# Shared expert's 24 steps written out, one portion of routing work or one weight unit behind each of DVE's products

## The chip, the cores and the metric

The kernel runs on one core of one Trainium2 chip. The metric is the device time of one launch, in microseconds (us).

## The reference, cut to what matters

One layer of a graph network on 1250 nodes with 512 features: layer norm, a GNN part (sum over edges, two 512x512 products), a linear attention part, a residual, then a feed-forward part with a shared expert and eight routed experts, of which each node takes two. The change lies in the shared expert and in the routing:

```python
h_shared = _swiglu(flat @ shared_in_w.T)            # 1250x512 by 512x2048, silu(a) * b -> 1250x1024
out_shared = h_shared @ shared_out_w.T + shared_out_b
g_idx = jnp.argmax(flat @ group_gate_w.T + group_bias, axis=-1)
e_probs = jax.nn.softmax(e_sel, axis=-1)            # over the 4 experts of the chosen group
topv, topi = jax.lax.top_k(e_probs, K)              # K = 2
topv = topv / (topv.sum(-1, keepdims=True) + 1e-08)
h_expert = _swiglu(flat @ expert_in_w.T)
for e in range(E):
    routed = routed + comb[:, e:e + 1] * (h_expert @ expert_out_weight[e].T)
```

## The kernel before, in words

The program is written out engine by engine; semaphores alone order the engines among themselves, and each engine takes its instructions in the order written. Every matrix is held as the sum of two float16 halves (hi and lo), and `product` (L1301's helper) multiplies hi by hi, hi by lo and lo by hi. A **weight unit** is a 128x2048 float32 piece: SP loads it into one of the two halves of `stage`, ACT writes its hi half (`split_hi`, L460), DVE its lo half (`split_lo`, L769), and only then does SP load the unit after next into that half. Units U_EXP to U_EXP + 7 are the first eight of the routed experts' output weights.

Order of the work: layer norm, adjacency matrix and attention, GNN products, second layer norm with the gates' logits and the routed experts' hidden rows (`norm2`, stored to DRAM as `hid`), then **the shared expert's first product in 24 steps** (`sin`), its second product in 10 tiles (`sout`), and last the routed experts on 27 tiles of 128 gathered rows (`routed`).

A step n of the 24 (n = 6u + 3*m2 + c: 8 blocks of 128 hidden features by 3 column ranges of 417 or 416 nodes) runs like this. PE makes 24 matmuls into the PSUM pair of banks 2c and 2c + 1, so that there are three pairs and step n + 3 takes the pair of step n again. ACT takes silu of the first bank (L673, `sil_s`), DVE multiplies by the second (L1221, `h_s`), ACT writes the hi half (L676, `hsh`) and POOL the lo half (L396, `hsl`). What couples the engines are these waits:

```python
pe.wait_ge(si_mul, 6 * u + n - 2)     # PE, step n: DVE's product of step n - 3 is done
act.wait_ge(si_mul, 6 * u + n + 1)    # ACT: between silu and hi half of a step, DVE's product of that step
dve.wait_ge(si_lo, 6 * u + n - 1)     # DVE, step n: POOL's lo half of step n - 2
```

Between its products DVE also does the **routing**: choice of group (`choose_group`), choice of two experts (`choose_experts`), running counts (`count_choices`), places in the experts' tiles (`place_choices`, `slot_rows`, `slot_columns`) and the tables of rows and weights (`slot_tables`). PE takes part three times: rank sums (L1547 to L1549) once the counts stand (`rank_in`), slot sums (L1557) once the one-hot tables stand (`hots_ok`), and the transposed counts (L1566) once the tables are read (`slots_ok`). ACT takes one exponential (L681) for the softmax and copies the counts (L696). Seven weight units are split in the same stage, in pairs: ACT two hi halves, then DVE two lo halves.

Of the kernel before, what the change touches and what calls it, by code (L numbers as in the profile page):

```python
# [12 lines left out]
ACT = mybir.ActivationFunctionType  # L13
# [5 lines left out]
P = 125  # L19
T = N_NODES // P  # L20
KB = D // 128
HB = HID // 128
EXPERTS, GROUPS, PER_GROUP = 8, 2, 4
# [20 lines left out]
JW = 32  # L44
# [14 lines left out]
S_H = 2.0 ** 4  # L59
# [21 lines left out]
def gps_layer(nc, d, out, hid_dram):  # L81
# [6 lines left out]
    with ExitStack() as ctx:  # L88
# [366 lines left out]
        def _(act):  # L455
            def split_hi(u, slot, half=None):

                half = u % 2 if half is None else half
                act.wait_ge(stage_in, 16 * (u + 1))
                act.activation(wslots[:, slot, 0, :], stage[:, half, :], ACT.Copy, scale=S_W).then_inc(w_hi, 1)  # L460
# [201 lines left out]

            def expert_units(u, n):
                for q in range(n):
                    split_hi(2 * u + (U_EXP + q), 2 * u + q, (U_EXP + q) % 2)

            def sin(u, m2, c):
# [26 lines left out]
            act.wait_ge(cnt_ps, 1)  # L694
            for g, n in ((0, 8), (1, 2)):
                act.activation(cntT[0:EXPERTS, g * 8 * P:(g * 8 + n) * P].rearrange("p (t c) -> p t c", c=P),  # L696
                               ps16[0:EXPERTS, 6 + g, 0:n * 128].rearrange("p (t c) -> p t c", c=128)[:, :, 0:P],
                               ACT.Copy, scale=S_H).then_inc(cnt_ok, 1)
            for n in range(1, 6):
                sin(3, n // 3, n % 3)  # L700

# [54 lines left out]
        def _(dve):  # L756
# [314 lines left out]
            def plane(k, n=EXPERTS):  # L1071
                return rt[:, k, :, 0:n]
# [32 lines left out]
            def choose_experts():  # L1105
# [7 lines left out]
                link(dve.scalar_tensor_tensor(out=plane(6, pg), in0=plane(3, pg), scalar=-2.0, in1=plane(2, pg),  # L1113
                                              op0=ALU.mult, op1=ALU.add))
                choose(plane(6, pg), second, plane(4, pg))
                link(dve.tensor_tensor(total, best, second, ALU.add))
# [13 lines left out]
            def count_choices():  # L1130

                link(dve.memset(before[:, 0, :], 0.0))
                for t in range(T):
                    link(dve.tensor_tensor(before[:, t + 1, :], before[:, t, :], mask16[:, t, :], ALU.add))
                dve.nop().then_inc(rank_in, 1)
                dve.memset(cntT[:, :], S_H)
                link(dve.tensor_scalar(thr[:, :], iop[0:P, 0:JW + 1], 128.0, None, ALU.mult))
                dve.nop().then_inc(const2_ok, 1)

            def place_choices():  # L1140
# [21 lines left out]
                dve.tensor_copy(eidt[:, :], eids[:, 0:JW]).then_inc(eid_ok, 1)  # L1162

                link(dve.tensor_scalar(rt[:, 8, 4, :], start_e, 128.0, None, ALU.mult))
                link(dve.tensor_tensor(plane(6), ps[0:P, 6, 0:T * EXPERTS].rearrange("p (t e) -> p t e", t=T),
# [5 lines left out]
            def slot_rows():  # L1171
# [4 lines left out]
                link(dve.tensor_reduce(j_f, ge16[:, :, 1:], AX.X, ALU.add))  # L1176
                link(dve.scalar_tensor_tensor(out=p_f, in0=j_f, scalar=-128.0, in1=slot_f, op0=ALU.mult, op1=ALU.add))
                dve.tensor_tensor(hot_p[:, :, :],
                                  iop[0:P, :].rearrange("p (n j) -> p n j", n=1).broadcast_to((P, 2 * T, 128)),
                                  p_f.rearrange("p (n j) -> p n j", j=1).broadcast_to((P, 2 * T, 128)), ALU.is_equal)  # L1180

            def slot_columns():
# [3 lines left out]
                link(dve.tensor_copy(c16[:, :], tk[:, 4, :]))  # L1186
                link(dve.tensor_tensor(lo_f, tk[:, 4, :], c16[:, :], ALU.subtract))

                def spread(ap):
# [20 lines left out]

            def expert_units(u, n):
                for q in range(n):
                    split_lo(2 * u + (U_EXP + q), 2 * u + q, (U_EXP + q) % 2)

            def sin(u, m2, c):
# [26 lines left out]
            for c in range(3):  # L1242
                sin(1, 1, c)
            expert_units(2, 2)
            sin(2, 0, 0)
            slot_tables()
            for n in range(1, 6):
                sin(2, n // 3, n % 3)
            expert_units(3, 1)
            for n in range(6):  # L1250
                sin(3, n // 3, n % 3)
            for u in range(7, 2 * EXPERTS - LATE):
# [39 lines left out]
        def _(pe):  # L1292
# [248 lines left out]

            for n in range(6):
                sin(0, n // 3, n % 3)
            sin(1, 0, 0)

            pe.wait_ge(rank_in, 1)
            pe.matmul(ps[0:P, 6, 0:T * EXPERTS], ones[0:P, 0:P], before[:, 0:T, :], start=True, stop=False)  # L1547
            pe.matmul(ps[0:P, 6, 0:T * EXPERTS], tri[0:P, 0:P], mask16[:, :, :], start=False, stop=True)
            pe.matmul(ps[0:P, 6, 128:128 + EXPERTS], ones[0:P, 0:P], before[:, T, :], start=True, stop=True)\  # L1549
              .then_inc(rank_ps, 1)  # L1550
            for n in range(1, 6):
                sin(1, n // 3, n % 3)
            sin(2, 0, 0)

            pe.wait_ge(hots_ok, 1)
            for n in range(2 * T):
                ins = pe.matmul(ps[:, 7, 0:4 * JW], hot_p[:, n, :], hot_j[:, n, :, :], start=n == 0,  # L1557
                                stop=n == 2 * T - 1)
            ins.then_inc(slot_ps, 1)
            for n in range(1, 6):  # L1560
                sin(2, n // 3, n % 3)
            sin(3, 0, 0)

            pe.wait_ge(slots_ok, 1)
            for t in range(T):
                ins = pe.transpose(ps16[0:EXPERTS, 6 + t // 8, (t % 8) * 128:(t % 8) * 128 + P], mask16[:, t, :],  # L1566
                                   ident[0:P, 0:P])
            ins.then_inc(cnt_ps, 1)
            for n in range(1, 6):
                sin(3, n // 3, n % 3)  # L1570

# [122 lines left out]
```

## Time and profile before

| | us |
|---|---|
| median of 3 runs | 746.09 (744.95 to 747.46) |
| the profiled execution, its own time | 741.12 |
| its span in the trace | 739.4 |
| mean granted clock of TensorE over the span | 0.982 |

The trace is of one execution. Each row names an engine (PE for TensorE's matmuls, PEld for its weight loads, DVE, ACT, POOL, SP), the line of the kernel, the tiles written and read, and in brackets the idle time of that engine before the row with what ended it.

### The profile page before, as it was taken

The page shows a single profiled execution, that of the slowest core. Times are in us where ns is not written, and L with a number is a line of the kernel's source. Part 1 is how long each engine was busy: PE and PEld are TensorE (multiplying, and loading weights), DVE is VectorE, ACT ScalarE, POOL GpSimd, SP SyncE. Part 2 cuts the span into 40 slices and gives each one's busy share as a digit, 9 for nine tenths or more (in the row PEclk, how much of TensorE's full clock was granted, in tenths as well). Part 3 has the DMA queues.
Part 4 walks back from the last instruction along what each step waited for, and adds up shares of the span by engine and source line. Part 5 has one row for each costly group of instructions (what it writes and reads, how often), then busy time and mean ns, then how long its engine had stood idle before and what let it go on. Part 6 is the DMA issues. An engine that isn't in the chain of part 4 may idle for free.

```text
span 739.4 us, 12214 instructions
## 1 busy us (share of the span) xinstructions
PE 682.3 (92%) x3930; PEld 412.1 (56%) x3931; DVE 310.0 (42%) x695; ACT 297.0 (40%) x433; POOL 177.9 (24%) x206
## 2 busy tenths in 40 slices
PE   0599999998999899999999799999999899999993
PEld 0377676675555566666665345556555445555551
DVE  6798647446655445334313695212113342111110
ACT  4386565420556455455443424321004453222220
POOL 2000000049000011111111212223002656454441
PEclk9999999999999999999999999999999999999998
DMA  9221000001534122010010332115112996666653
GB/s 237 89 64 52 1 2 1 1 15 47 182 114 171 57 85 86 31 52 30 28 55 29 114 113 82 41 51 185 56 42 81 268 272 158 129 128 129 128 101 41
DMA packets 17741, 65.55 MB, mean 89 GB/s; under 512 B 2345, under 2 KB 2685, under 8 KB 13737
## 3 DMA queue, kind: packets, MB, share of 16 engines
q1 hardware_dynamic: 6911, 35.38, 14.5%
q0 software_dynamic: 7776, 21.24, 13.4%
q10 hardware_dynamic: 3018, 8.46, 3.4%
q8 instruction: 22, 0.36, 0.2%
q14 instruction: 14, 0.11, 0.1%
HBM read 49.79 MB, written 15.28 MB: 88 GB/s over the span
## 4 chain that ended last, share of the span: by engine, by line
PE 57%; issue 18%; DVE 11%; POOL 5%; DMA 4%; ACT 4%; DVEq 0%; POOLq 0%; SPq 0%; ACTq 0%
PE ps L1301 44%; PE ps L1386 4%; PE ps L1441 3%; DVE wslots L769 3%; PE ps L1581 3%; POOL he L382 2%; DMA got<-hid,gcur 2%; ACT wslots L460 2%; POOL x_sb L368 1%; PE ps L1326 1%; DMA hid<-he 1%; PE ps L1597 1%; POOL out L427 1%; DVE st L806 1%; DVE h_s L1221 1%
## 5 line engine op out<-in xcount | busy, mean ns | idle before, releaser
L1301 PE MATMUL ps<-wslots,heT 128*128 x648 | 144.9, 380 | 0.7 <-ACT heT L721 0.5
L1301 PE MATMUL ps<-fT,wslots 128*128 128x417 f16 (+1 forms) x576 | 104.7, 343 | 5.7 <-DVE h_s L1221 5.7
L1301 PE MATMUL ps<-wslots,fT 128*125 128x512 f16 x480 | 108.6, 384 | 0.5 <-DVE fT L1059 0.3
L1301 PEld LDWEIGHTS ps<-wslots,heT 128*128 128x128 f16 x648 | 63.1, 98 | 71.5 <-issue 2.1
L769 DVE SCALAR_TENSOR_TENSOR wslots<-stage,wslots 128x2048 f16<-128x2048 f32 (+1 forms) x31 | 72.0, 2332 | 58.1 <-ACT wslots L460 58.0
L1301 PEld LDWEIGHTS ps<-fT,wslots 128*128 128x128 f16 x576 | 55.9, 98 | 53.4 <-DVE h_s L1221 7.8
L1301 PEld LDWEIGHTS ps<-wslots,fT 128*125 (+1 forms) x480 | 65.2, 138 | 36.6 <-issue 1.4
L1301 PE MATMUL ps<-wslots,xnT 128*125 128x512 f16 x240 | 59.3, 399 | 13.1 <-DVE wslots L769 12.0
L382 POOL TENSOR_TENSOR he<-h,he 125x512 f16<-125x512 f32 x20 | 23.1, 1155 | 180.2 <-ACT he L632 180.2
L460 ACT ACTIVATE wslots<-stage 128x2048 f16<-128x2048 f32 (+1 forms) x31 | 58.6, 1904 | 17.4 <-DMA stage<-weights 14.9
L427 POOL DMA_INDIRECT out<-y,scur x27 | 46.8, 1732 | 58.4 <-ACT y L739 35.2
L1271 DVE COPY heT<-ps 128x1024 f16<-128x1024 f16 x27 | 18.6, 689 | 97.2 <-PE ps L1581 97.2
L721 ACT ACTIVATE heT<-ps 128x1024 f16<-128x1024 f16 x27 | 27.6, 1023 | 65.0 <-PE ps L1581 50.0
L739 ACT ACTIVATE y<-ps,wsl 128x512 f32<-128x512 f32 x27 | 18.5, 686 | 85.2 <-PE ps L1301 85.1
L1301 PEld LDWEIGHTS ps<-wslots,xnT 128*125 128x125 f16 x240 | 32.7, 143 | 31.8 <-issue 9.0
L1301 PE MATMUL ps<-wslots,hsh 128*125 128x512 f16 x160 | 48.1, 382 | 0.0
L1441 PE MATMUL ps<-adjT,xn 125*128 125x417 f16 (+1 forms) x240 | 44.9, 343 | 1.4 <-DVE h1T L1009 0.7
L928 DVE TENSOR_SCALAR hot_key<-key_id,key 128x250 f16<-128x250 f16 (+1 forms) x200 | 45.4, 302 | 0.0
L396 POOL TENSOR_TENSOR hsl<-h_s,hsh 128x417 f32 (+1 forms) x24 | 22.6, 942 | 88.3 <-ACT hsh L676 88.3
L360 POOL TENSOR_TENSOR adjT<-adjT,ident 125x125 f16<-125x125 f16 x10 | 5.6, 561 | 137.4 <-ACT adjT L527 137.4
L413 POOL DMA_INDIRECT got<-hid,gcur x27 | 30.4, 1124 | 22.3 <-POOL gcur L410 21.5
L410 POOL COPY gcur<-gidx 128x1 uint32 (+1 forms) x27 | 22.3, 825 | 54.9 <-PE ps L1581 54.9
(235 smaller groups left out, 870.0 us busy)
## 6 DMA issues: line engine op xcount, KB each, us to landing
stage<-weights SPq DMA_DIRECT2D x31, 1024.0 KB, 4.9
hid<-he ACTq DMA_DIRECT2D x10, 500.0 KB
out<-acc ACTq DMA_DIRECT2D x10, 250.0 KB
x_sb<-x SPq DMA_DIRECT2D x2, 896.0 KB
out<-pad ACTq DMA_DIRECT2D x2, 256.0 KB, 2.2
x_sb<-x SPq DMA_DIRECT2D x1, 448.0 KB
got<-hid,gcur POOLq DMA_INDIRECT x27, 5.0
out<-y,scur POOLq DMA_INDIRECT x27, 4.9
```

What stands on the lines that cost most here:

```text
L382: pool.tensor_tensor(he[:, b, 1, j * 512:(j + 1) * 512], h32[:, j, :], he[:, b, 0, j * 512:(j + 1) * 512], ALU.subtract).then_inc(ei_lo, 1)
L396: pool.tensor_tensor(hsl[:, 2 * u + m2, at:at + w], h32_s[:, n % 2, 0:w], hsh[:, 2 * u + m2, at:at + w], ALU.subtract).then_inc(si_lo, 1)
L410: pool.tensor_copy(gcur[:, b:b + 1], gidx[:, bass.ds(j, 1)]).then_inc(idx_ok, 1)
L413: pool.indirect_dma_start(out=got[:, b, :], out_offset=None, in_=hid_dram[:, :], in_offset=bass.IndirectOffsetOnAxis(ap=gcur[:, b:b + 1], ...
L427: pool.indirect_dma_start(out=out[:, :], out_offset=bass.IndirectOffsetOnAxis(ap=scur[:, b:b + 1], axis=0), in_=y[:, b, :], in_offset=None ...
L460: act.activation(wslots[:, slot, 0, :], stage[:, half, :], ACT.Copy, scale=S_W).then_inc(w_hi, 1)
L721: act.activation(heT[b][:, 0, :, :], ps16[:, 4 + 2 * b, :].rearrange("p (h n) -> p h n", h=HB), ACT.Copy).then_inc(ht_hi, 1)
L769: dve.scalar_tensor_tensor(out=wslots[:, slot, 1, :], in0=stage[:, half, :], scalar=S_W, in1=wslots[:, slot, 0, :], op0=ALU.mult, op1=ALU. ...
L928: ins = dve.tensor_scalar(hot_key[:, place, at:at + w], key_id[:, lo:lo + w], float(p * 2 * KW), key[:, bass.ds(chunk + q, 1)], ALU.add, A ...
L1301: ins = pe.matmul(out_ap, left(lh, k), right(rh, k), start=start and k + lh + rh == 0, stop=stop and k == blocks - 1 and lh == 1)
L1386: ins = pe.matmul(ps[:, bank, lo:lo + w], hot_row[:, place, :, q], hot_key[:, place, at:at + w], start=False, stop=True, skip_group_check= ...
L1441: ins = pe.matmul(ps[:, banks[c], 0:w], xn[:, h, s, m * 128:(m + 1) * 128], adjT[:, s, at:at + w], start=s + h == 0, stop=s == T - 1 and h ...
```

## The change

ACT's loop over u is written out. The experts' units are no longer split in pairs: each of the seven hi halves follows a step of its own on ACT (after steps 2, 4, 8, 10, 13, 16 and 18), each lo half a step of its own on DVE (after 4, 6, 10, 12, 15, 18 and 20). The routing functions are cut into more pieces (`choose_second` off `choose_experts`, `thresholds` off `count_choices`, `place_slots` off `place_choices`, `row_hots` off `slot_rows`, `column_hots` off `slot_columns`), with at most one lot of them behind one product. PE makes the rank sums after step 7 (before: 6), the slot sums after 16 (before: 12) and the transposed counts after 19 (before: 18). ACT takes the exponential after step 1 (before: 0) and the copy of the counts after 20 (before: 18). No arithmetic is added or taken away.

```diff
 # ScalarE (act)
-            sin(0, 0, 0)
-
-            act.wait_ge(sel_ok, 1)
-            act.activation(rt[:, 2, :, 0:PER_GROUP], rt[:, 1, :, 0:PER_GROUP], ACT.Exp).then_inc(sel_exp, 1)
-            sin(0, 0, 1)
-            sin(0, 0, 2)
-            expert_units(0, 2)
-            for c in range(3):
-                sin(0, 1, c)
-            with act.Fori(1, 3) as u:
-                expert_units(u, 2)
-                for n in range(6):
-                    sin(u, n // 3, n % 3)
-            expert_units(3, 1)
-            sin(3, 0, 0)
...
+            HI_AFTER = {2: 0, 4: 1, 8: 2, 10: 3, 13: 4, 16: 5, 18: 6}
+            for n in range(24):
+                sin(n // 6, n % 6 // 3, n % 3)
+                if n == 1:
+                    act.wait_ge(sel_ok, 1)
+                    act.activation(rt[:, 2, :, 0:PER_GROUP], rt[:, 1, :, 0:PER_GROUP], ACT.Exp).then_inc(sel_exp, 1)
+                if n in HI_AFTER:
+                    split_hi(U_EXP + HI_AFTER[n], HI_AFTER[n])
+                if n == 20:
+                    act.wait_ge(cnt_ps, 1)
...
 # VectorE (dve)
-            sin(0, 0, 0)
+            sin_steps(0, 1)
             choose_group()
-            sin(0, 0, 1)
+            sin_steps(1, 3)
             choose_experts()
-            sin(0, 0, 2)
-            expert_units(0, 2)
-            sin(0, 1, 0)
+            sin_steps(3, 4)
+            choose_second()
+            sin_steps(4, 5)
+            low_unit(0)
+            sin_steps(5, 6)
             count_choices()
-            sin(0, 1, 1)
-            sin(0, 1, 2)
-            expert_units(1, 2)
-            sin(1, 0, 0)
+            sin_steps(6, 7)
+            low_unit(1)
+            sin_steps(7, 8)
+            thresholds()
+            sin_steps(8, 9)
             place_choices()
-            sin(1, 0, 1)
+            sin_steps(9, 10)
+            place_slots()
             slot_rows()
-            sin(1, 0, 2)
+            sin_steps(10, 11)
+            low_unit(2)
+            sin_steps(11, 12)
+            row_hots()
+            sin_steps(12, 13)
+            low_unit(3)
+            sin_steps(13, 14)
             slot_columns()
...
+            sin_steps(14, 15)
+            column_hots()
+            sin_steps(15, 16)
+            low_unit(4)
+            sin_steps(16, 18)
             slot_tables()
...
+            sin_steps(18, 19)
+            low_unit(5)
+            sin_steps(19, 21)
+            low_unit(6)
+            sin_steps(21, 24)
...
 # TensorE (pe)
+            for n in range(24):
+                sin(n // 6, n % 6 // 3, n % 3)
+                if n == 7:
+                    ranks()
+                if n == 16:
+                    slot_sums()
+                if n == 19:
+                    count_columns()
```

How the instructions stand now, at two places. **DVE, products of steps 2 to 6, before** (`h_s` is the product of a step, `wslots<-stage` the lo half of a unit, L1132 to L1137 `count_choices`, L1128 the end of `choose_experts`):

```order
L1128 TENSOR_TENSOR mask_100<-oh_102 125x80
L1221 SCALAR_TENSOR_TENSOR h_s<-ps,sil_s 128x416
L769 SCALAR_TENSOR_TENSOR wslots<-stage,wslots 128x2048 x2
L1221 SCALAR_TENSOR_TENSOR h_s<-ps,sil_s 128x417
L1132 MEMSET before 125x4
L1134 TENSOR_TENSOR before<-before,mask_100 125x8 x10
L1136 MEMSET cntT 9x1250
L1137 TENSOR_SCALAR thr<-iop 125x33
L1221 SCALAR_TENSOR_TENSOR h_s<-ps,sil_s 128x417
L1221 SCALAR_TENSOR_TENSOR h_s<-ps,sil_s 128x416
L769 SCALAR_TENSOR_TENSOR wslots<-stage,wslots 128x2048 x2
L1221 SCALAR_TENSOR_TENSOR h_s<-ps,sil_s 128x417
```

And DVE, products of steps 4 to 8, **after the change** (L1118 is the end of the choice of experts, L1218 is the product, L756 the lo half):

```order
L1118 TENSOR_TENSOR mask_100<-oh_102 125x80
L1218 SCALAR_TENSOR_TENSOR h_s<-ps,sil_s 128x417
L756 SCALAR_TENSOR_TENSOR wslots<-stage,wslots 128x2048
L1218 SCALAR_TENSOR_TENSOR h_s<-ps,sil_s 128x416
L1122 MEMSET before 125x4
L1124 TENSOR_TENSOR before<-before,mask_100 125x8 x10
L1218 SCALAR_TENSOR_TENSOR h_s<-ps,sil_s 128x417
L756 SCALAR_TENSOR_TENSOR wslots<-stage,wslots 128x2048
L1218 SCALAR_TENSOR_TENSOR h_s<-ps,sil_s 128x417
L1129 MEMSET cntT 9x1250
L1130 TENSOR_SCALAR thr<-iop 125x33
L1218 SCALAR_TENSOR_TENSOR h_s<-ps,sil_s 128x416
```

The first pair of lo halves stood between the products of steps 2 and 3, with the choice of both experts ahead of the product of step 2; now one lo half stands behind the product of step 4 and one behind that of step 6, with the running counts between, and the thresholds (L1129, L1130) two products behind the counts.

**PE, steps 5 to 13, before** (24 matmuls are a step; a step of 416 columns ends each round of three):

```order
L1301 MATMUL ps<-fT,wslots 128x416 x24
L1301 MATMUL ps<-fT,wslots 128x417 x24
L1547 MATMUL ps<-before,ones 125x80
L1548 MATMUL ps<-mask_100,tri 125x80
L1549 MATMUL ps<-before,ones 125x8
L1301 MATMUL ps<-fT,wslots 128x417 x24
L1301 MATMUL ps<-fT,wslots 128x416 x24
L1301 MATMUL ps<-fT,wslots 128x417 x48
L1301 MATMUL ps<-fT,wslots 128x416 x24
L1301 MATMUL ps<-fT,wslots 128x417 x24
L1557 MATMUL ps<-hot_j,hot_p 128x128 x20
L1301 MATMUL ps<-fT,wslots 128x417 x24
```

And PE from step 5 on, **after the change**:

```order
L1316 MATMUL ps<-fT,wslots 128x416 x24
L1316 MATMUL ps<-fT,wslots 128x417 x48
L1559 MATMUL ps<-before,ones 125x80
L1560 MATMUL ps<-mask_100,tri 125x80
L1561 MATMUL ps<-before,ones 125x8
L1316 MATMUL ps<-fT,wslots 128x416 x24
L1316 MATMUL ps<-fT,wslots 128x417 x48
L1316 MATMUL ps<-fT,wslots 128x416 x24
L1316 MATMUL ps<-fT,wslots 128x417 x48
L1316 MATMUL ps<-fT,wslots 128x416 x24
L1316 MATMUL ps<-fT,wslots 128x417 x48
L1567 MATMUL ps<-hot_j,hot_p 128x128 x20
```

The rank sums moved one step back, from behind the first step of a round to behind the second, and the slot sums from behind step 12 to behind step 16; the matmuls themselves are the same.

## Rows read from the trace of the kernel before

**Rows 1.** the page: busy time of each engine, share of the span, instructions

```profile
PE 682.3 (92%) x3930; PEld 412.1 (56%) x3931; DVE 310.0 (42%) x695; ACT 297.0 (40%) x433; POOL 177.9 (24%) x206
```

**Rows 2.** windows over the stage of 24 steps; its header names the columns

```profile
core 0: us, PE busy (x) PEld busy (x) DVE busy (x) ACT busy (x) POOL busy (x), PEclk, DMA share, GB/s
...
416.30:420.60 4.30, 4.26 (x16) 2.01 (x17) 3.51 (x12) 0.96 (x2) 0.98 (x1) 0.65 0.54 189
...
451.10:498.50 47.40, 47.40 (x277) 26.00 (x274) 14.09 (x20) 16.66 (x27) 10.38 (x11) 1.00 0.20 67
```

**Rows 3.** who waited for DVE's products (L1221), in us and times

```profile
  PE ps L1301: 5.7, 5
```

**Rows 4.** timeline of PE: start, length, line, tiles, count [idle before]

```profile
386.59 21.39 PE L1301 MATMUL ps<-fT,wslots 128*128 128x417 f16 x120
408.93 4.40 PE L1301 MATMUL ps<-fT,wslots 128*128 128x416 f16 x24 [0.96 <-DVE h_s L1221]
416.34 5.86 PE L1301 MATMUL ps<-fT,wslots 128*128 128x417 f16 x24 [3.02 <-DVE h_s L1221]
422.04 0.20 PE L1547 MATMUL ps<-before,ones 125*125 125x80 f16 x1
...
449.89 1.33 PE L1557 MATMUL ps<-hot_j,hot_p 125*128 125x128 f16 x20
451.06 25.61 PE L1301 MATMUL ps<-fT,wslots 128*128 128x417 f16 x144
476.60 0.71 PE L1566 MATMUL ps<-ident,mask 125*8 125x125 f16 x10
477.25 21.38 PE L1301 MATMUL ps<-fT,wslots 128*128 128x417 f16 x120
498.55 0.64 PE L1597 MATMUL ps<-bias,cntT 9*125 9x512 f16 x2
```

**Rows 5.** timeline of DVE in the same stage

```profile
402.23 0.16 DVE L1107 TENSOR_SCALAR rt<-iop 125x4 f32<-125x4 f32 x1
...
405.04 0.20 DVE L1086 TENSOR_REDUCE rt<-rt 125x10 f32<-125x40 f32 x1
...
408.28 0.59 DVE L1221 SCALAR_TENSOR_TENSOR h_s<-ps,sil_s 128x416 f32<-128x416 f32 x1
411.29 4.49 DVE L769 SCALAR_TENSOR_TENSOR wslots<-stage,wslots 128x2048 f16<-128x2048 f32 x2 [2.42 <-ACT wslots L460]
...
416.34 2.72 DVE L1134 TENSOR_TENSOR before<-before,mask 125x8 f16<-125x8 f16 x10
...
433.26 0.15 DVE L1164 TENSOR_SCALAR rt<-rt 125x8 f32<-125x8 f32 x1
...
435.33 0.84 DVE L1172 TENSOR_TENSOR ge<-tk,thr 125x660 f16<-125x660 f32 x1
...
437.27 2.83 DVE L1178 TENSOR_TENSOR hot_p<-iop,tk 125x2560 f16<-125x2560 f32 x1
```

**Rows 6.** timeline of ACT: first silu, table load, exponential, first pair of units

```profile
396.19 0.52 ACT L673 ACTIVATE sil_s<-ps 128x417 f32<-128x417 f32 x1 [7.42 <-DMA hid<-he]
...
397.95 1.28 ACT L681 ACT_TABLE_LOAD   x1
399.62 0.24 ACT L681 ACTIVATE rt<-rt 125x40 f32<-125x40 f32 x1 [0.39 <-DVE rt L1103]
...
409.36 3.69 ACT L460 ACTIVATE wslots<-stage 128x2048 f16<-128x2048 f32 x2
```

**Rows 7.** timeline: POOL and DVE side by side near 398 us

```profile
398.15 0.92 POOL L396 TENSOR_TENSOR hsl<-h_s,hsh 128x417 f32 x1 [7.55 <-ACT hsh L676]
398.18 0.94 DVE L1101 TENSOR_TENSOR rt<-rt 125x40 f32<-125x40 f32 x1
```

**Rows 8.** the page's DMA issues: size of one and us to landing

```profile
stage<-weights SPq DMA_DIRECT2D x31, 1024.0 KB, 4.9
```

**Rows 9.** timeline of PE later, its longest wait after this stage

```profile
579.89 1.86 PE L1581 MATMUL ps<-ident,got 128*128 128x128 f16 x16 [2.46 <-DMA got<-hid,gcur]
```

More of the change, by code:

```diff
@@ L660, in _ @@
             act.wait_ge(hid_out, 16 * T)
-            def expert_units(u, n):
-                for q in range(n):
-                    split_hi(2 * u + (U_EXP + q), 2 * u + q, (U_EXP + q) % 2)
             def sin(u, m2, c):
@@ L676, in sin @@
                 act.activation(hsh[:, 2 * u + m2, at:at + w], h32_s[:, n % 2, 0:w], ACT.Copy).then_inc(si_hi, 1)
-            sin(0, 0, 0)
-            act.wait_ge(sel_ok, 1)
-            act.activation(rt[:, 2, :, 0:PER_GROUP], rt[:, 1, :, 0:PER_GROUP], ACT.Exp).then_inc(sel_exp, 1)
-            sin(0, 0, 1)
-            sin(0, 0, 2)
-            expert_units(0, 2)
-            for c in range(3):
-                sin(0, 1, c)
-            with act.Fori(1, 3) as u:
-                expert_units(u, 2)
-                for n in range(6):
-                    sin(u, n // 3, n % 3)
-            expert_units(3, 1)
-            sin(3, 0, 0)
[L694 to L700, printed above, removed]
+            HI_AFTER = {2: 0, 4: 1, 8: 2, 10: 3, 13: 4, 16: 5, 18: 6}
[8 more added lines that the diff above has]
+                    act.wait_ge(cnt_ps, 1)
+                    for g, count in ((0, 8), (1, 2)):
+                        act.activation(cntT[0:EXPERTS, g * 8 * P:(g * 8 + count) * P].rearrange("p (t c) -> p t c", c=P),
+                                       ps16[0:EXPERTS, 6 + g, 0:count * 128].rearrange("p (t c) -> p t c", c=128)[:, :, 0:P],
+                                       ACT.Copy, scale=S_H).then_inc(cnt_ok, 1)
             act.wait_ge(pad_ok, 1)
@@ L1135, in count_choices, with thresholds @@
                 dve.nop().then_inc(rank_in, 1)
+            def thresholds():
                 dve.memset(cntT[:, :], S_H)
@@ L1162, in place_choices, with place_slots @@
                 dve.tensor_copy(eidt[:, :], eids[:, 0:JW]).then_inc(eid_ok, 1)
+            def place_slots():
+                start_e = rt[:, 8, 2, :]
                 link(dve.tensor_scalar(rt[:, 8, 4, :], start_e, 128.0, None, ALU.mult))
@@ L1223, in sin, with sin_steps, low_unit @@
                                          op0=ALU.mult, op1=ALU.mult).then_inc(si_mul, 1)
-            sin(0, 0, 0)
+            def sin_steps(lo, hi):
+                for n in range(lo, hi):
+                    sin(n // 6, n % 6 // 3, n % 3)
+            def low_unit(j):
+                split_lo(U_EXP + j, j)
+            sin_steps(0, 1)
             choose_group()
-            sin(0, 0, 1)
+            sin_steps(1, 3)
             choose_experts()
-            sin(0, 0, 2)
-            expert_units(0, 2)
-            sin(0, 1, 0)
-            count_choices()
-            sin(0, 1, 1)
-            sin(0, 1, 2)
-            expert_units(1, 2)
-            sin(1, 0, 0)
+            sin_steps(3, 4)
[3 more added lines that the diff above has]
+            sin_steps(5, 6)
+            count_choices()
+            sin_steps(6, 7)
[3 more added lines that the diff above has]
+            sin_steps(8, 9)
             place_choices()
-            sin(1, 0, 1)
+            sin_steps(9, 10)
+            place_slots()
             slot_rows()
-            sin(1, 0, 2)
-            slot_columns()
[L1242 to L1245, printed above, removed]
-            slot_tables()
[L1247 to L1251, printed above, removed]
+            sin_steps(10, 11)
[5 more added lines that the diff above has]
+            sin_steps(13, 14)
+            slot_columns()
+            sin_steps(14, 15)
[3 more added lines that the diff above has]
+            sin_steps(16, 18)
+            slot_tables()
+            sin_steps(18, 19)
[3 more added lines that the diff above has]
+            sin_steps(21, 24)
             for u in range(7, 2 * EXPERTS - LATE):
@@ L1540, in sin @@
                 ins.then_inc(si_ps, 1)
[L1542 to L1570, printed above, removed]
+            def ranks():
+                pe.wait_ge(rank_in, 1)
+                pe.matmul(ps[0:P, 6, 0:T * EXPERTS], ones[0:P, 0:P], before[:, 0:T, :], start=True, stop=False)
+                pe.matmul(ps[0:P, 6, 0:T * EXPERTS], tri[0:P, 0:P], mask16[:, :, :], start=False, stop=True)
+                pe.matmul(ps[0:P, 6, 128:128 + EXPERTS], ones[0:P, 0:P], before[:, T, :], start=True, stop=True)\
+                  .then_inc(rank_ps, 1)
@@ new lines, in slot_sums, with count_columns @@
+            def slot_sums():
+                pe.wait_ge(hots_ok, 1)
+                for n in range(2 * T):
+                    ins = pe.matmul(ps[:, 7, 0:4 * JW], hot_p[:, n, :], hot_j[:, n, :, :], start=n == 0,
+                                    stop=n == 2 * T - 1)
+                ins.then_inc(slot_ps, 1)
+            def count_columns():
+                pe.wait_ge(slots_ok, 1)
+                for t in range(T):
+                    ins = pe.transpose(ps16[0:EXPERTS, 6 + t // 8, (t % 8) * 128:(t % 8) * 128 + P], mask16[:, t, :],
+                                       ident[0:P, 0:P])
+                ins.then_inc(cnt_ps, 1)
```

7 lines of the change are left out of this document (4 added, 3 removed).

## The prediction

> **What bounds the kernel now.** I read the page first: TensorE is busy for 682.3 us, 92% of the span, DVE for 310 [rows 1]. The kernel as a whole is bound by PE, so a change on DVE and ACT can only give what PE idles for in this stage, and what its clock loses there.
>
> The second view is who waits for DVE's products: PE five times, 5.7 us in all [rows 3]. The third is PE's timeline [rows 4]. Step 5 starts at 408.93 after 0.96 us of idle time, step 6 at 416.34 after 3.02; the other three waits (steps 10, 11 and 12) share the 1.7 us that are left. The fourth is the windows: from 416.30 to 420.60, right behind the long wait, the granted clock is 0.65, a mix of the 1.2 and 2.4 GHz levels, though PE is busy all the time; from 451.10 on it is 1.00 [rows 2].
>
> The cause stands in DVE's timeline [rows 5]. From 402.23 to 408.28 DVE chooses both experts (6.05 us) while the product of step 2 waits. Then come ACT's pair of hi halves, 3.69 us [rows 6], and DVE's pair of lo halves, 4.49 us, before the product of step 3. A product may be some 7 us late before PE feels it: PE needs it three steps on, and a step takes 4.257 us (six of them from 451.06 to 476.60) [rows 4]. Choice and pair together take 6.05 + 3.69 + 4.49 = 14.2 us in a row, with few products between.
>
> **What the stage takes without a stall.** It runs from 386.59 to 498.55, 111.96 us [rows 4]. Bare: 24 x 4.257 = 102.2 us, the slot sums 451.06 - 449.89 = 1.17, the transposed counts 477.25 - 476.60 = 0.65, the rank sums about 0.2 (the row of 0.20 at 422.04; they overlap, so I take 0.15). Sum 104.1 us. So there are **7.8 us** to be had: 5.7 of idle time and 2.1 that the low clock and the restarts cost.
>
> **Part by part.**
>
> *Units split singly.* No work is added: seven hi halves at 3.69/2 = 1.85 us and seven lo halves at 4.49/2 = 2.25 us, before and after. The 2.42 us in which DVE waited for ACT ahead of a pair [rows 5] go, since each hi half now stands two steps ahead of its lo half; that costs nothing off DVE's own path. On ACT a hi half, a silu (0.52) and a hi half of the step (about as long) are 2.9 us of a 4.257 us step.
>
> *Routing cut in pieces.* The longest lots behind one product are now: second choice, 408.28 - 405.04 = 3.24 us; the places, 434.8 - 433.26 = 1.5 (read off the start of the next product, 0.5 before the row at 435.33) plus the rows up to 437.27, 1.94, together 3.5; counts 2.85; one-hots by row 2.83; first choice 405.04 - 402.23 = 2.8; a unit 2.3 [rows 5]. With a product of 0.59 the fullest step holds 4.1 us, below 4.257. DVE never falls further back than it is.
>
> *Is it in time at the start?* I work it through by those durations. ACT can't begin before 396.19, when the hidden rows are stored [rows 6]. Product 0 ends at 397.3; PE wants its banks at 386.59 + 3 x 4.257 = 399.4: 2.0 us early. The choice of group lets the exponential start at 399.6, so it ends there [rows 6], and product 1 at 400.2. Its hi half (0.55), two table loads of 1.28 and the exponential's 0.24 [rows 6] bring ACT to 403.6, silu 2 to 404.1 and product 2 to 404.7; wanted at 407.9, 3.2 early. First choice, then product 3 ends at 408.3 (wanted 412.1), second choice, product 4 at 412.1 to 412.8 (wanted 416.4), unit, product 5 at 416.3 (wanted 420.6), counts to 419.3, product 6 at 420.4 (wanted 424.9), unit, product 7 at 423.3. From product 8 on the pieces fit and DVE waits for PE. No product is late; the smallest margin is the old one of step 0.
>
> *PE's three inserts.* Rank sums wait for the counts: ready at 419.3, PE gets there at 386.59 + 8 x 4.257 = 420.6, **1.4 us of margin, the tightest new place**. Behind that wait stand steps 8 and on, and DVE's `place_choices`. Slot sums: one-hots done about 3.7 us after step 14, reached 8.5 us after it. Counts: tables read 2.6 us after step 17, reached 8.5 us after it. ACT copies the counts after step 20, with nothing but `sout` waiting. All nothing.
>
> *POOL and DVE.* POOL's lo half of step 0 starts at 398.15 for 0.92 us, and a DVE operation of 125x40 elements that begins 0.03 us later takes 0.94, where its neighbours of that size take 0.20 [rows 7]: the two exclude each other. So each lot can grow by up to 0.7 us a step, some of which is in the durations above; the split choice can meet POOL twice, and I let product 4 slip to 412.8 for it. Nearest row to the other side: a lo half of a unit that has begun can hold POOL off for at most its 2.25 us, and POOL's result is wanted two steps (8.5 us) on. Nothing.
> The Trainium skill (SBUF — State Buffer, "SBUF: two separate sides") calls this a lock on a shared port pair, held for the whole instruction, between DVE with two SBUF inputs and a GpSimd operation that reads SBUF. By that rule, which speaks against putting units and portions right behind products, every one of the 24 steps would charge DVE up to 0.92 us; read strictly, the fullest step would hold 5.0 us and slip by 0.8.
>
> *SP's loads.* A unit takes 4.9 us to land [rows 8] and starts when the lo half two units back is done. Tightest are units 4 and 6: lo half of unit 2 ends 3.6 us after step 10, hi half of unit 4 is due after step 13, 10.5 us later by my steps. Nothing. The load of unit 8 leaves some 9 us before the stage's end instead of 20, and is wanted 60 us later.
>
> *Afterwards.* All that follows (`sout`, gathers, late units, scatters) is started by PE, by the last products or by each other, nothing by a fixed time; so I let the whole stage's gain pass on.
>
> **Sum.** 741.12 - 7.8 = 733.3 us for the profiled execution. It lies 4.97 us below the median of the three runs; nothing says where, so the same gain goes off the median: 746.09 - 7.8 = **738.3 us**.
>
> **Rivals.**
> 1. *Lateness comes back elsewhere* (12%): DVE's collisions with POOL add up ahead of the counts, PE waits at the rank sums or at a product, 1 to 3 us. For it: the 1.4 us margin and rows 7; against: the margins of 3 us and more behind. Gain 4.8 to 6.8, 739.3 to 741.3 us.
> 2. *The clock loss is not always there* (8%). The 2.1 us belong to one 3.02 us wait of one execution; the wait of 0.96 us before it shows no such fall. If timed runs lose no clock at it, only 5.7 us go: 740.4 us; if they lose it at all five waits, 4 x 1.4 = 5.6 more are gained: 732.7. (1.4 us: step 6 took 420.6 + 1.4 up to the rank sums at 422.04, against 4.257.) The Trainium skill (TensorE: Matmul & The Clock Gate, "What's actually happening") says that the point at which the clock changes varies from one case to the next; the trace shows one wait with a fall behind it and one without.
> 3. *Given back later* (5%): the routed part waits for a gather, 2.46 us at the most [rows 9], and if its gathers or unit loads came no earlier, all 7.8 would turn up there. Against: each of those starts is counted from the end of this stage. 746.1 us.
> 4. *Slower* (3%): ACT now takes a hi half in its own order in front of a silu, so a late unit holds all of ACT up, then DVE, then PE. It decides once a load lands 10.5 + 7 = 17.5 us after its issue instead of 4.9, and makes the kernel slower by over 0.3% when units 4 and 6 lose 10 us together, at some 22.5 us each: 748.5 us. Nothing in rows 8 points there; SP's queue has nothing else to carry in this stage.
> That the change doesn't do what it says is excluded by the order of instructions.
>
> **The numbers.** My case holds 72%. A measurement can tell 0.3% of 746.09, 2.2 us: faster is below 743.9. Cases 1 and 2 are faster too, 0.92 in all; case 3 is the same, 0.05; case 4 slower, 0.03. The range runs from 735.0 (the gain with the clock lost at two or three waits, and the low end of a spread of 1.3 us around the median) to 742.3 (case 1's 741.3 plus 1.0 of spread); what is left out are cases 3 and 4 and the last of case 2.
>
> **What would show it.** In the profile after: no PE wait on `h_s`, or under 0.5 us; granted clock 1.00 all through the stage; from the first matmul on 417 columns to the first bias matmul 104 us instead of 112; DVE's idle time before a unit's lo half gone; steps after the rank sums in line at 4.26 us. A wait in front of the rank sums would show rival 1, waits of `wslots` on `stage` rival 4, a longer stretch from the end of the stage to the last scatter than 740 - 498.55 = 241 us rival 3. The prediction is wrong if the stage stays over 108 us, or if it shortens and the total doesn't.

## The result, and the profile after

The changed kernel took 735.41 us (median of 4 executions, 733.37 to 735.78), the kernel before 745.52 (4 executions, 744.78 to 747.46). The ratio is 0.9855, with a 95% interval of 0.9839 to 0.9872: 10.8 us faster by that ratio, and 10.1 us between the two medians. Two more comparisons of the same two kernels are among the experiments. One execution of the kernel before, of 1036.15 us at a mean granted clock of 0.659, is in a slow state that no other execution shows, and is left out of every median. The profiled execution took 735.21 us, its span is 733.5.

The page, its span, the engines' busy time and POOL's lo halves (columns as in [rows 1], then busy us, mean ns, idle us before):

```profile
span 733.5 us, 12177 instructions
...
PE 679.4 (93%) x3930; PEld 411.4 (56%) x3931; DVE 312.3 (43%) x695; ACT 297.6 (41%) x433; POOL 188.4 (26%) x206
...
L396 POOL TENSOR_TENSOR hsl<-h_s,hsh 128x417 f32 (+1 forms) x24 | 34.0, 1417 | 68.8 <-ACT hsh L672 68.8
```

The same group of the page of the kernel before:

```profile
L396 POOL TENSOR_TENSOR hsl<-h_s,hsh 128x417 f32 (+1 forms) x24 | 22.6, 942 | 88.3 <-ACT hsh L676 88.3
```

PE has 3 us less of busy time with as many matmuls; in the stage it is 103.93 us against 106.24. The second profile of the kernel before (below) shows that the low clock is only about half of these 2.3 us. POOL's 24 lo halves, the same work, grew from 942 to 1417 ns each.

The timeline of PE through the stage, to be laid beside [rows 4]:

```profile
387.78 34.11 PE L1316 MATMUL ps<-fT,wslots 128*128 128x417 f16 x192
421.72 0.20 PE L1559 MATMUL ps<-before,ones 125*125 125x80 f16 x1
...
474.01 0.71 PE L1574 MATMUL ps<-ident,mask 125*8 125x125 f16 x10
474.66 17.12 PE L1316 MATMUL ps<-fT,wslots 128*128 128x416 f16 x96
491.71 0.64 PE L1612 MATMUL ps<-bias,cntT 9*125 9x512 f16 x2
```

192 matmuls now stand in one piece where [rows 4] show two waits. From the first matmul on 417 columns to the first bias matmul it is 491.71 - 387.78 = 103.93 us, against 111.96: **8.0 us less, in the stage alone**. The window over it, beside [rows 2]:

```profile
core 0: us, PE busy (x) PEld busy (x) DVE busy (x) ACT busy (x) POOL busy (x), PEclk, DMA share, GB/s
387.78:491.71 103.93, 103.93 (x611) 57.74 (x609) 56.41 (x110) 41.82 (x60) 34.77 (x26) 1.00 0.23 77
```

PE is busy for all of it, at the full granted clock. Who waited for DVE's products, beside [rows 3] and the row on ACT of the same view of before:

```profile
  ACT sil_s L669: 44.6, 18
...
who waited for it (us, times):
  ACT hsh L672: 22.7, 24
```

```profile
  ACT hsh L676: 43.0, 24
```

PE and its weight loads are gone from the list, and ACT waits 22.7 us for products, 43.0 before.

The timeline of all engines around the product of step 4 and the counts, some rows of it:

```profile
413.28 0.59 DVE L1218 SCALAR_TENSOR_TENSOR h_s<-ps,sil_s 128x417 f32<-128x417 f32 x1
413.79 2.28 DVE L756 SCALAR_TENSOR_TENSOR wslots<-stage,wslots 128x2048 f16<-128x2048 f32 x1
...
414.64 2.21 POOL L396 TENSOR_TENSOR hsl<-h_s,hsh 128x417 f32 x1 [3.52 <-ACT hsh L672]
...
416.69 0.59 DVE L1218 SCALAR_TENSOR_TENSOR h_s<-ps,sil_s 128x416 f32<-128x416 f32 x1 [0.62 <-ACT sil_s L669]
...
417.34 2.65 DVE L1124 TENSOR_TENSOR before<-before,mask 125x8 f16<-125x8 f16 x10
...
420.21 0.59 DVE L1218 SCALAR_TENSOR_TENSOR h_s<-ps,sil_s 128x417 f32<-128x417 f32 x1 [0.22 <-DVE before L1124]
...
421.72 0.20 PE L1559 MATMUL ps<-before,ones 125*125 125x80 f16 x1
```

Three readings. The product of step 4 ends at 413.87, 26.09 us after the stage's start; worked out ahead were 412.8 - 386.59 = 26.2. The counts end at 419.99 and PE reaches the rank sums at 421.72: a margin of 1.7 us where 1.4 were worked out. And POOL's lo half, behind DVE's lo half of a unit, takes 2.21 us and ends at 416.85, 0.8 us after DVE's unit (413.79 + 2.28 = 416.07); alone it takes 0.92 [rows 7], about as if it began when DVE let go.

### The profile page after: what moved, and what is told of

The parts are those of the page before. It is cut to its first block, busy times and chain, and to the rows that moved or that the text cites. A ratio compares the mean times of both kernels' runs of the same rounds, so it can differ in the third digit from the quotient of the medians.

```text
span 733.5 us, 12177 instructions
## 1 busy us (share of the span) xinstructions
PE 679.4 (93%) x3930; PEld 411.4 (56%) x3931; DVE 312.3 (43%) x695; ACT 297.6 (41%) x433; POOL 188.4 (26%) x206
## 4 chain that ended last, share of the span: by engine, by line
PE 79%; DVE 7%; DMA 4%; ACT 3%; issue 3%; POOL 2%; DVEq 0%; POOLq 0%; SPq 0%; ACTq 0%
PE ps L1316 65%; PE ps L1401 4%; PE ps L1456 3%; PE ps L1596 2%; DVE wslots L756 2%; DMA stage<-weights 2%; POOL x_sb L368 1%; ACT wslots L460 1%; PE ps L1341 1%; DMA got<-hid,gcur 1%; PE ps L1498 1%; PE ps L1612 1%; DVE st L793 1%; PE ps L1489 1%; PE ps L1353 0%
## 5 line engine op out<-in xcount | busy, mean ns | idle before, releaser
L1316 PE MATMUL ps<-fT,wslots 128*128 128x417 f16 (+1 forms) x576 | 102.4, 340 | 0.0
L756 DVE SCALAR_TENSOR_TENSOR wslots<-stage,wslots 128x2048 f16<-128x2048 f32 (+1 forms) x31 | 72.1, 2330 | 50.6 <-ACT wslots L460 50.5
L396 POOL TENSOR_TENSOR hsl<-h_s,hsh 128x417 f32 (+1 forms) x24 | 34.0, 1417 | 68.8 <-ACT hsh L672 68.8
```

The costliest lines, as they stand in the source:

```text
L396: pool.tensor_tensor(hsl[:, 2 * u + m2, at:at + w], h32_s[:, n % 2, 0:w], hsh[:, 2 * u + m2, at:at + w], ALU.subtract).then_inc(si_lo, 1)
L756: dve.scalar_tensor_tensor(out=wslots[:, slot, 1, :], in0=stage[:, half, :], scalar=S_W, in1=wslots[:, slot, 0, :], op0=ALU.mult, op1=ALU. ...
L1316: ins = pe.matmul(out_ap, left(lh, k), right(rh, k), start=start and k + lh + rh == 0, stop=stop and k == blocks - 1 and lh == 1)
```

## The experiments

"Stage" is always the time from the first matmul on 417 columns to the first bias matmul, in the profile of that kernel.

**The kernel before, unchanged (before_again).** No edit.

> The kernel before, unchanged, profiled a second time: the first profile (741.12 us) lies 4.4 us under the median of its timed runs, while that of the changed kernel (735.21) lies on its median. Theory A (the waits on DVE's products cost more in most executions than in the one profiled): this stretch from the first matmul on 417 columns to the first bias matmul takes 113.5 to 117 us instead of 111.96, with more low clock behind the waits. Theory B (the first profile was short elsewhere): the stage stays at 111.5 to 112.5 us and the rest of the span is 629.5 us or more instead of 627.4. With A the total is above 743 through the stage, with B through the rest.

Measured: 746.73 us, span 745.0. PE's timeline:

```profile
388.57 21.39 PE L1301 MATMUL ps<-fT,wslots 128*128 128x417 f16 x120
410.87 4.40 PE L1301 MATMUL ps<-fT,wslots 128*128 128x416 f16 x24 [0.92 <-DVE h_s L1221]
418.28 4.41 PE L1301 MATMUL ps<-fT,wslots 128*128 128x417 f16 x24 [3.02 <-DVE h_s L1221]
...
423.46 8.65 PE L1301 MATMUL ps<-fT,wslots 128*128 128x417 f16 x48 [0.64 <-DVE h_s L1221]
432.49 4.41 PE L1301 MATMUL ps<-fT,wslots 128*128 128x417 f16 x24 [0.37 <-DVE h_s L1221]
437.40 4.43 PE L1301 MATMUL ps<-fT,wslots 128*128 128x417 f16 x24 [0.50 <-DVE h_s L1221]
...
500.48 0.64 PE L1597 MATMUL ps<-bias,cntT 9*125 9x512 f16 x2
```

The window behind the long wait (columns: us, busy time of PE, PEld, DVE, ACT, POOL, then PEclk, DMA share, GB/s):

```profile
418.28:422.50 4.22, 4.22 (x24) 2.38 (x25) 3.48 (x12) 0.93 (x2) 0.99 (x1) 1.00 0.53 186
```

And PE's waits after the stage, one row of the waits (total, times, longest):

```profile
PE ps L1581 <- DMA got<-hid,gcur: 6.4, 4, 2.2
```

The stage is 500.48 - 388.57 = 111.91 us: theory A falls. The rest of the span is 633.1 us against 627.4 in the first profile: theory B holds, the first profile was short outside the stage. Of these 5.7 us, 2.0 lie ahead of the stage (it starts at 388.57, not 386.59) and 3.7 behind it, where PE waits 3.0 us more for gathers. There is more in it. The long wait is 3.02 us again, but the clock behind it is 1.00 here and was 0.65 in [rows 2]; step 6 starts 29.71 us into the stage here and 29.75 there, and ends 1.4 us sooner. That gains nothing: PE then waits 0.64 and 0.37 us more, and step 10 starts 48.83 us into the stage here, 48.88 there. DVE's chain sets the pace, and what a full clock gives PE, PE spends waiting for DVE. The windows over the whole stage, first profile and second:

```profile
386.59:498.55 111.96, 106.24 (x610) 57.77 (x608) 54.01 (x110) 41.03 (x60) 23.37 (x26) 0.98 0.21 72
388.57:500.48 111.91, 105.13 (x611) 57.32 (x609) 53.98 (x110) 41.04 (x60) 23.43 (x26) 1.00 0.21 72
```

With no fall of the clock PE is still busy for 105.13 us, 1.2 more than the 103.93 of the changed kernel. It waits seven times, so each interruption costs about 0.17 us besides the wait itself. That splits the 8.0 us of the stage into 6.8 of idle time and 1.2 of restarts here, and into 5.7 of idle time, about 0.85 of restarts and 1.45 of low clock (step 6 took 5.86 us and not 4.41) in the first profile.

**Units split singly, routing as before (units_alone).**

```diff
             choose_group()
-            sin_steps(1, 3)
+            sin_steps(1, 2)
             choose_experts()
-            sin_steps(3, 4)
             choose_second()
+            sin_steps(2, 4)
+            count_choices()
+            thresholds()
             sin_steps(4, 5)
             low_unit(0)
...
-                if n == 7:
+                if n == 6:
                     ranks()
-                if n == 16:
+                if n == 12:
                     slot_sums()
-                if n == 19:
+                if n == 18:
                     count_columns()
```

The other pieces of the routing stand at their old places too, behind products 6, 7, 8 and 12, and so do ACT's exponential (after step 0) and its copy of the counts (after 18).

> The changed kernel with its units split singly, but the routing uncut and at its old places (behind products 0, 1, 3, 6, 7, 8 and 12, PE's inserts after steps 6, 12 and 18). My theory (lateness adds up lot by lot and a product may be about 7 us late): the uncut choice of experts makes product 2 late for step 5 by about 1.0 us, small waits of 0.1 to 0.9 us at steps 7, 11 and 12, no wait of 3 us; PE idle 2 us in the stage, stage 106 us, time 736.5 to 738.5 beside 735.4 for the full change. Rival (the pairs of units alone made the waits): no wait at all, time as the full change.

Measured: 739.04 us beside 744.74 for the kernel before, ratio 0.9926 (0.9900 to 0.9952). PE's timeline:

```profile
389.05 21.39 PE L1311 MATMUL ps<-fT,wslots 128*128 128x417 f16 x120
411.40 8.64 PE L1311 MATMUL ps<-fT,wslots 128*128 128x416 f16 x48 [0.97 <-DVE h_s L1219]
...
441.78 4.41 PE L1311 MATMUL ps<-fT,wslots 128*128 128x417 f16 x24 [0.39 <-DVE h_s L1219]
...
494.69 0.64 PE L1607 MATMUL ps<-bias,cntT 9*125 9x512 f16 x2
```

Stage 105.64 us, 1.7 more than the full change. The wait of 0.97 us in front of step 5 is the one of the kernel before, 0.96 [rows 4]: the uncut choice of experts makes it, and the pairs have no part in it. At steps 7 and 11 I expected 0.1 to 0.2 us and there was none, at step 12 0.9 and it was 0.39. The time is 0.5 us above the range I had given. The 3.02 us wait is gone: the pairs made that one. Single units alone bring 6.3 of the 8.0 us in the stage.

**Routing cut, units in pairs (routing_alone).**

```diff
-            HI_AFTER = {2: 0, 4: 1, 8: 2, 10: 3, 13: 4, 16: 5, 18: 6}
+            HI_AFTER = {2: [0, 1], 5: [2, 3], 11: [4, 5], 17: [6]}
...
+            low_unit(0)
+            low_unit(1)
             choose_experts()
             sin_steps(3, 4)
             choose_second()
-            sin_steps(4, 5)
-            low_unit(0)
-            sin_steps(5, 6)
+            sin_steps(4, 6)
+            low_unit(2)
+            low_unit(3)
             count_choices()
```

> The changed kernel with the routing cut and placed as there, but the units in pairs at their old places (behind products 2, 5, 11 and 17 on both engines). My theory: product 3 is late for step 6 by about 3.2 us, and the counts behind product 5 come behind a pair, so that PE waits about 6 us in front of the rank sums; with the clock's fall behind both, stage 115 to 117 us, time 745 to 748, no better than the kernel before. Rival (the uncut routing alone made the waits): under 1 us of waits, time 735 to 737.

Measured: 747.97 us beside 744.74, ratio 1.0049 (1.0027 to 1.0070), slower than the kernel before. PE's timeline:

```profile
387.00 25.61 PE L1310 MATMUL ps<-fT,wslots 128*128 128x417 f16 x144
414.84 8.96 PE L1310 MATMUL ps<-fT,wslots 128*128 128x417 f16 x48 [2.23 <-DVE h_s L1219]
429.95 0.33 PE L1553 MATMUL ps<-before,ones 125*125 125x80 f16 x1 [6.15 <-DVEq L1126]
...
501.95 0.64 PE L1606 MATMUL ps<-bias,cntT 9*125 9x512 f16 x2
```

Stage 114.95 us. The wait in front of the rank sums (PE waits there for the counts' last instruction) is 6.15 us, the one in front of step 6 2.23 where 3.2 were expected. Cutting the routing and moving the inserts is worth nothing by itself as it was done here: with the pairs left, the counts, now behind product 5, come behind the second pair, and PE's insert waits for both. No run tries the cut routing and the pairs with the counts at another place.

**One wait made on purpose (one_wait), and the same with less (three_copies, two_copies).** Four, three or two further copies of the one-hots by row ahead of the real one, which write the same values again:

```diff
             sin_steps(11, 12)
+            for k in range(4):
+                link(dve.tensor_tensor(hot_p[:, :, :],
+                                       iop[0:P, :].rearrange("p (n j) -> p n j", n=1).broadcast_to((P, 2 * T, 128)),
+                                       p_f.rearrange("p (n j) -> p n j", j=1).broadcast_to((P, 2 * T, 128)), ALU.is_equal))
             row_hots()
```

> The changed kernel with four more copies of the one-hots by row (2.83 us each, the same result written again) behind product 11, which make one product late and nothing else: PE waits once, about 3.3 us, in front of step 15. It prices one wait of the size of the 3.02 us one in the kernel before. If a wait costs itself and the clock loss seen in the first profile (1.4 to 2.1 us), the timed difference to the changed kernel is 4.7 to 5.4 us (740.1 to 740.8). Theory A (a wait costs more in timed executions): 6 us or more. If the clock often stays up: 3.3 to 3.8 us.

Measured with four copies: 742.33 us, ratio 0.9961 (0.9939 to 0.9983). PE's timeline, and the windows behind the wait:

```profile
386.80 34.11 PE L1320 MATMUL ps<-fT,wslots 128*128 128x417 f16 x192
...
454.50 11.56 PE L1320 MATMUL ps<-fT,wslots 128*128 128x417 f16 x48 [3.79 <-DVE h_s L1218]
...
497.58 0.64 PE L1616 MATMUL ps<-bias,cntT 9*125 9x512 f16 x2
```

```profile
454.50:458.00 3.50, 3.50 (x11) 1.52 (x12) 3.47 (x4) 1.76 (x4) 2.28 (x2) 0.50 0.06 9
458.00:461.00 3.00, 3.00 (x12) 1.37 (x11) 2.17 (x7) 2.29 (x3) 0.84 (x1) 0.60 0.94 328
```

Stage 110.78 us, 6.85 more than the changed kernel. The wait is 3.79 us (3.3 expected); of the other 3.06 some 0.17 are the restart, and about 2.9 the clock: 0.50 for 3.5 us, that is the 1.2 GHz level, and 0.60 for three more, with PE busy all the time. PE doesn't wait again behind it: here DVE isn't the pace, so the low clock costs its full price. That is more than the 1.4 to 2.1 us that I had given from the first profile. In time it is 742.33 - 736.72 = 5.6 us beside the median of all executions of the changed kernel (below), and 6.9 beside that of the first comparison (735.41), so the timed runs don't tell my 4.7 to 5.4 us from theory A's 6 or more. The profile has 6.85 us in the stage, above my range.

> With three copies: the wait of 3.79 us shrinks by the 2.83 us of one copy to about 0.96 us. My theory: such a short wait brings no fall of the clock, so the stage takes 103.9 + 1.0 = 104.9 us, and the time is 1 us above the changed kernel (0 to 2.5). Rival (the low clock, 3.06 us of the 6.85 behind the long wait, comes with any wait in this stage): stage 107 us or more.

Measured with three: 739.59 us, ratio 0.9925 (0.9899 to 0.9950).

```profile
387.43 34.11 PE L1320 MATMUL ps<-fT,wslots 128*128 128x417 f16 x192
...
452.27 8.67 PE L1320 MATMUL ps<-fT,wslots 128*128 128x417 f16 x48 [0.93 <-DVE h_s L1218]
461.49 1.34 PE L1571 MATMUL ps<-hot_j,hot_p 125*128 125x128 f16 x20 [0.55 <-DVE hot_j L1197]
...
493.18 0.64 PE L1616 MATMUL ps<-bias,cntT 9*125 9x512 f16 x2
```

Stage 105.75 us: 0.93 for the product, 0.55 in front of the slot sums, which I had not expected, some 0.3 for two restarts, and no fall of the clock.

> As the kernel with four copies of the one-hots (one wait of 3.79 us), but with two, so 5.65 us less work on DVE behind product 11. My theory (a product may be late by two steps of PE, less silu and product, at no cost): the wait is gone (3.79 - 5.65 is below nothing), the stage is 103.9 us and the time that of the changed kernel within 1.5 us. Rival (any lateness on DVE costs in proportion): 5.65/11.3 of the 6.85 us that the stage lost, 3.4 us more than the changed kernel.

Measured with two: 737.30 us, ratio 0.9895 (0.9865 to 0.9924); the stage is 491.00 - 387.07 = 103.93 us, that of the changed kernel to the hundredth. **5.65 us of further work on DVE cost nothing, the next 2.83 cost 1.8 us, the next 5.0.** The cost has a threshold, which by the wait of 3.79 us behind four copies lies at 11.3 - 3.79 = 7.5 us of further work, and the rival of proportional cost falls.

**The rank sums back behind step 6 (ranks_early).**

```diff
-                if n == 7:
+                if n == 6:
                     ranks()
```

> The changed kernel with PE's rank sums back behind step 6, where they stood before, all else as changed. In the profile of the changed kernel DVE's counts end at 420.0 us and PE passes behind step 7 at 421.7, 1.7 us later; behind step 6 it passes at 417.5. My theory: PE waits 2.6 us in front of the rank sums, and with or without a fall of the clock behind it the stage takes 106.5 to 108.5 us, the time 2.6 to 4.5 us above the changed kernel. Rival (the move of the rank sums was not needed, since the counts come early enough): stage 103.9.

Measured: 741.42 us beside 744.78, ratio 0.9939 (0.9915 to 0.9963). PE's timeline, and the windows behind:

```profile
389.16 29.85 PE L1316 MATMUL ps<-fT,wslots 128*128 128x417 f16 x168
421.46 0.25 PE L1559 MATMUL ps<-before,ones 125*125 125x80 f16 x1 [2.45 <-DVEq L1125]
...
497.43 0.64 PE L1612 MATMUL ps<-bias,cntT 9*125 9x512 f16 x2
```

```profile
420.00:424.00 4.00, 2.54 (x11) 1.29 (x12) 3.61 (x8) 0.55 (x1) 1.39 (x2) 0.74 0.47 195
424.00:428.00 4.00, 4.00 (x21) 2.02 (x19) 0.36 (x1) 0.21 (x1) 1.14 (x1) 0.84 0.57 193
```

The wait is 2.45 us (2.6 expected), the stage 108.27: 4.34 us lost, 1.9 of them to the clock and the restart. With the counts behind product 5, where PE's insert stands is worth half of what the whole change brings.

**The changed kernel twice more (after_again, after_third).** No edit.

> The changed kernel, unchanged, timed and profiled again beside the kernel before. The stage takes 111.9 us in both profiles of the kernel before (111.96 and 111.91, one with a fall of the clock and one without) and 103.93 in the one of the changed kernel: a gain of 8.0 us in the stage. If the first comparison's 10.1 to 10.8 us was the draw of four executions out of a spread of 6 us (my theory now), the stage is 103.9 again and the difference of the medians is 7 to 9 us, the ratio 0.988 to 0.991. If something outside the stage gained too, it stays at 10 to 11 us (0.9855).

> The changed kernel a third time, to size the gain: the first comparison gave a ratio of 0.9855 (0.9839 to 0.9872), the second 0.9909 (0.9883 to 0.9935), whose intervals do not touch, with stages of 103.93 and 103.92 us. My theory (the stage's 8.0 us is the gain, the rest is the draw of gather waits and of the clock after the stage): ratio 0.988 to 0.991, stage 103.9, and the gather waits behind the stage anywhere from 1.6 to 6.4 us. Rival (the change also helps outside the stage by 2 to 3 us): ratio at or below 0.987.

Measured: 738.72 us beside 746.27, ratio 0.9909 (0.9883 to 0.9935), stage 103.92; and 737.24 beside 744.78, ratio 0.9890 (0.9855 to 0.9924), stage 103.93. All executions of the two kernels in their timed comparisons together: kernel before 744.95 us (median of 57, 741.63 to 749.44), changed kernel 736.72 (median of 16, 733.22 to 740.09), **a difference of 8.2 us**. The rest of the span outside the stage moves by itself from execution to execution, and in part PE's waits for the gathers of the routed part go with it (one profile of each run):

| kernel | span | stage | rest | waits for gathers |
|---|---|---|---|---|
| before | 739.4 | 111.96 | 627.4 | 3.4 |
| before_again | 745.0 | 111.91 | 633.1 | 6.4 |
| changed | 733.5 | 103.93 | 629.6 | 3.3 |
| after_again | 734.1 | 103.92 | 630.2 | 4.9 |
| after_third | 734.6 | 103.93 | 630.7 | 3.7 |
| two_copies | 731.3 | 103.93 | 627.4 | 1.6 |
| three_copies | 739.2 | 105.75 | 633.5 | 5.7 |
| units_alone | 737.3 | 105.64 | 631.7 | 4.3 |
| routing_alone | 742.9 | 114.95 | 628.0 | 2.2 |
| one_wait | 740.5 | 110.78 | 629.7 | 3.4 |
| ranks_early | 740.7 | 108.27 | 632.4 | 4.5 |

The rest has a spread of 6.1 us, whichever kernel it is. It is longest in three_copies and before_again, the two with the longest waits, and 627.4 us both with 1.6 us of such waits and with 3.4: the gathers are a part of the spread and not all of it.

## Why the prediction was right where it was, and what failed

*The bound and the sum.* Right. The stage was to take 104.1 us and takes 103.93 (once 103.92) in three profiles of the changed kernel; the gain was to be 7.8 us, it is 8.0 in the stage and 8.2 over all executions. The sum needs only the stage's length and the bare steps, so the wrong split below did not touch it.

*The range.* This is the step that failed: its term "a spread of 1.3 us around the median", taken from three executions, was too small. Single executions of the kernel before lie up to 7.8 us apart (57 of them), those of the changed one 6.9 (16). The first comparison drew all four of the changed kernel from the low half of its 16, while the four of the kernel before have their median 0.6 us above that of all 57. The changed kernel's median of 735.41 us is still inside the range by 0.4; its ratio applied to the kernel before beside it, 0.9855 x 745.52 = 734.7 us, lies below the low end of 735.0. That it missed by so little is luck: the low end holds some 2 us for clock losses at a second and third wait, which neither profile of the kernel before shows, and without them it would have been 738.3 - 1.3 = 737.0, above even the median of all executions of the changed kernel (736.72). The profiled execution at 741.12 against a median of 746.09 was a sign of that spread; I wrote that nothing says where the 4.97 us lie and went on with a narrow range. That the first ratio and the second have intervals that don't touch I can't explain beyond the draw of few executions, and it stays open; the third (0.9890) and all executions together stand with the second.

*The split of the 7.8 us into 5.7 of idle time and 2.1 of low clock and restarts.* Wrong as a mechanism, though the sum stood: it took the low clock for a price of its own. Rival 2 made two prices of it (740.4 without a fall, 732.7 with five). The first is refuted: with no fall the stage took 111.91 us instead of 111.96, since DVE's chain was the pace through the waits up to step 12 and PE only swapped slow matmuls for waiting, 6.8 us of it instead of 5.7. Five falls no run shows. The Trainium skill (TensorE: Matmul & The Clock Gate, "What's actually happening") ties the clock to how busy PE has been of late; the rows agree in so far as every fall seen in this stage stands behind a wait of PE of 2.45 us or more, but with 1.00 behind one wait of 3.02 us and 0.65 behind another of the same length they show that the length alone doesn't decide it. What it costs depended on who set the pace behind the wait: nothing in the kernel before, about 2.9 us in one_wait.

*Lots and lateness.* Right. No product and no insert was late. The allowance was tried at one product, 12, whose lot is the one-hots by row: 5.65 us more are free there, and the threshold lies at 7.5. Product 4 and the margin at the rank sums came within 0.3 us of the working.

*Units split singly.* Right: in the stage DVE was idle for 9.8 us ahead of its lo halves before, waiting for ACT, and for 0.0 now, and units_alone has most of the gain.

*POOL and DVE.* Right that it costs nothing: I let a lo half of a unit hold POOL off for at most 2.25 us, and behind a unit POOL's operation takes at most 2.26 us, 1.3 more than alone (behind the one-hots by row once 2.74). What I didn't work out is how often: it is 11.4 us more busy time on POOL over its 24 operations. On DVE, "never falls further back" failed for one step:

```profile
432.06 0.24 DVE L1164 TENSOR_TENSOR rt<-oh,rt 125x80 f32<-125x80 f32 x1
...
432.46 0.98 POOL L396 TENSOR_TENSOR hsl<-h_s,hsh 128x417 f32 x1 [3.29 <-ACT hsh L672]
432.61 0.93 DVE L1164 TENSOR_TENSOR rt<-oh,rt 125x80 f32<-125x80 f32 x1
```

The same operation takes 0.24 us ahead of POOL's and 0.93 behind it, and product 10 starts 435.79 - 431.08 = 4.71 us after product 9 where my working had 4.1 and a step of PE has 4.257. DVE had it back by product 11, which waits for its silu again, and PE never felt it. The strict reading, by which each of the 24 steps would charge DVE up to 0.92 us, is too much: DVE's busy time in the stage rose by 2.4 us (54.01 to 56.41). The Trainium skill (SBUF — State Buffer, "SBUF: two separate sides") has the first comer hold the pair for the whole instruction; the rows agree: 2.21 us for an operation that takes 0.92 alone, ended 0.8 us after DVE's, while DVE's own 2.28 is unchanged.

*Rivals 1, 3 and 4.* None came. PE waits neither at the rank sums nor for products. The stretch from the stage's end to the end of the span, the sign that I had named for rival 3 with 241 us, is 241.8, 242.9 and 243.8 us in the three profiles of the changed kernel. But it is 240.9 and 244.5 in the two of the kernel before, so the sign was too sharp for its own spread; it is the 8.2 us over all executions beside the stage's 8.0 that show nothing given back. And the gain rules out that late units made the kernel slower.

## What to carry to other kernels

Where PE has three buffers ahead of a slower chain, count how far each item may be late and put no lot behind one product that makes it later than that; below that threshold work on the side engine is free, above it each us costs one and more. Splitting the units singly was the larger part of this change (6.3 us in the stage by itself); cutting the routing and moving PE's inserts, with the units left in pairs, lost 3 us and adds 1.7 on top of the split units, so measure the parts together as well as alone. And take the range from the spread of the executions, not from three of them: a profile 5 us away from the median is a measure of that spread.

## What the runs showed of the hardware

PE's wait of 2.23 us (routing_alone) and one of 3.02 (before_again) brought no fall of the clock, others of 2.45 (ranks_early), 3.02 (before), 3.79 and 6.15 us did (0.50 from 430 to 434 us in routing_alone, behind the last); behind those of 0.92 to 0.97 the granted clock stayed at 1.00. Behind the wait of 3.79 us the granted clock was 0.50 for 3.5 us though PE was busy throughout.

An interruption of PE cost about 0.17 us besides the wait, at full clock: 1.2 us for seven waits in before_again, 0.34 for two in three_copies. POOL's operation of 0.92 us took up to 2.74 us where a DVE operation with two inputs in SBUF had started first, and a DVE operation of 0.24 us took 0.93 where POOL's had.
